# A 5x5 depthwise convolution by patches on four column tiles in plain float32, in place of banded 128x128 contractions split into high and low halves

**Profiler page.** How to read it: one execution, slowest core, us unless ns; L and a number is a source line. 1 busy time by engine, 2 the same in 40 slices (tenths; PEclk the granted TensorE clock), 3 DMA queues, 4 the chain that set the end, 5 groups by cost and what they waited for, 6 DMA issues and landing times. The chain is left out here.

```text
span 1402.0 us, 41556 instructions
## 1 busy us (share of the span) xinstructions
PE 1306.5 (93%) x14567; PEld 1136.4 (81%) x14567; DVE 1214.8 (87%) x2357; ACT 869.8 (62%) x1551; POOL 414.2 (30%) x375
## 2 busy tenths in 40 slices
PE   4999999999995999999999999999999989999998
PEld 3888888888875988999889998899988975666665
DVE  4877877877876999999999999999999967888887
ACT  3666666666654866668666686666866634454544
POOL 3444344444331111011111111101111005666666
PEclk8999999999998999999999999999999999999999
DMA  5466767677678878766777667876678343777774
GB/s 140 145 202 218 223 193 223 195 226 217 196 215 228 186 181 203 186 157 158 185 201 188 158 157 184 201 189 157 158 182 200 94 145 119 212 216 212 214 215 137
DMA packets 266239, 259.94 MB, mean 185 GB/s; under 512 B 13920, under 2 KB 227168, under 8 KB 260064
## 3 DMA queue, kind: packets, MB, share of 16 engines
q1 hardware_dynamic: 266208, 259.54, 67.3%
HBM read 158.82 MB, written 100.66 MB: 185 GB/s over the span
## 5 line engine op out<-in xcount | busy, mean ns | idle before, releaser
L730 PE MATMUL ps_dw<-raw_hi,hankel_hi 128*128 128x256 f32 x1152 | 348.1, 302 | 23.0 <-DVE raw_lo L895 9.6
L732 PE MATMUL ps_dw<-raw_hi,hankel_lo 128*128 128x256 f32 x1152 | 332.1, 288 | 0.0
L731 PE MATMUL ps_dw<-raw_lo,hankel_hi 128*128 128x256 f32 x1152 | 331.7, 288 | 0.0
L730 PEld LDWEIGHTS ps_dw<-raw_hi,hankel_hi 128*128 128x128 f32 x1152 | 220.7, 192 | 32.5 <-issue 32.3
L895 DVE TENSOR_TENSOR raw_lo<-raw_stage,raw_hi 128x256 fp32r<-128x256 f32 x384 | 233.9, 655 | 12.3 <-ACT raw_hi L833 7.4
L833 ACT CAST raw_hi<-raw_stage 128x512 fp32r<-128x512 f32 x192 | 228.1, 1189 | 9.6 <-DMA raw_stage<-raw_qkv 9.6
L731 PEld LDWEIGHTS ps_dw<-raw_lo,hankel_hi 128*128 128x128 f32 x1152 | 220.7, 192 | 0.0
L732 PEld LDWEIGHTS ps_dw<-raw_hi,hankel_lo 128*128 128x128 f32 x1152 | 220.3, 191 | 0.0
L1184 POOL TENSOR_TENSOR q_scaled_lo<-q_scaled,q_scaled_hi 128x512 fp32r<-128x512 f32 x128 | 161.1, 1280 | 130.3 <-ACT q_scaled_hi L1151 130.3
L891 DVE TENSOR_TENSOR hankel_lo<-hankel,hankel_hi 128x768 fp32r<-128x768 f32 x192 | 186.2, 970 | 8.3 <-ACT hankel_hi L828 8.2
L828 ACT CAST hankel_hi<-hankel 128x768 fp32r<-128x768 f32 x192 | 161.1, 840 | 4.4 <-DVE dw_v L965 3.4
(11 more groups left out here) (161 smaller groups left out, 2949.5 us busy)
## 6 DMA issues: line engine op xcount, KB each, us to landing
raw_stage<-raw_qkv SPq DMA_DIRECT2D x48, 1024.0 KB, 8.7
raw_qkv<-raw_stage SPq DMA_DIRECT2D x45, 1024.0 KB, 5.4
hankel<-in_taps SPq DMA_DIRECT2D x96, 292.0 KB, 5.8
hankel<-in_taps SPq DMA_DIRECT2D x96, 290.0 KB, 6.6
x_in<-in_x SPq DMA_DIRECT2D x64, 256.0 KB, 3.1
x_steps<-x SPq DMA_DIRECT2D x64, 256.0 KB, 2.1
q_aggregated<-raw_stage SPq DMA_DIRECT2D x256, 64.0 KB, 2.0
raw_stage<-q_aggregated SPq DMA_DIRECT2D x64, 256.0 KB, 3.4
```

The source lines that it names most:

```text
L730: pe.matmul(out, hankel_hi[k][:, c, at], raw_hi[k][:, c, :, tiles], start=m == 0, stop=False)
L731: pe.matmul(out, hankel_hi[k][:, c, at], raw_lo[k][:, c, :, tiles], start=False, stop=False)
L732: mm = pe.matmul(out, hankel_lo[k][:, c, at], raw_hi[k][:, c, :, tiles], start=False, stop=m == 2)
```

**Timings so far.**

- time, median of 3 runs: 1403.25 us (1401.36 to 1407.21)
- the profiled execution: 1403.78 us; span in the trace 1402.0 us
- busy share of the span: PE 93%, PEld 81%, DVE 87%, ACT 62%, POOL 30%
- convolution matmuls (L730 to L732): 3 x 1152, first start at 436.9 us, last at 1134.7 us
- raw_lo (L895), 128x256: x384, 655 ns each
- raw_hi (L833), 128x512: x192, 1189 ns each
- hankel_lo (L891), 128x768: x192, 970 ns each
- dw_v out of PSUM (L922), 128x256: x128, 682 ns each
- slab of a group (raw_stage<-raw_qkv): x48, 1024.0 KB
- taps of a group (hankel<-in_taps): x192, 292.0 or 290.0 KB, four of them a group
- q to HBM (q_aggregated<-raw_stage): x256, 64.0 KB

**Computes.**

```python
# x: (8, 128, 64, 64) float32
# 1. attention along image rows, with a residual
q = einsum('bchw,oc->bhwo', x, wq) + bq        # k, v alike
attn = softmax(einsum('bhqc,bhkc->bhqk', q, k) * scale)
x = x + transpose(einsum('bhqk,bhkc->bhqc', attn, v)) * Wp
# 2. multi-scale linear attention
qkv = einsum('oc,bchw->bohw', w_qkv, x)        # 384 channels = 48 groups of 8
dw  = depthwise 5x5 convolution of qkv, zero padding of 2
agg = einsum('goi,bgihw->bgohw', w_pw, dw.reshape(B, 48, 8, H, W))
ms  = concatenate([qkv, agg], axis=1)          # 32 heads of q, k, v, 8 channels each
q, k = relu(q), relu(k); v padded with a column of ones
kv  = einsum('bhnd,bhne->bhde', k, v)          # per image and head
out = einsum('bhnd,bhde->bhne', q, kv);  att = out[..., :-1] / (out[..., -1:] + 1e-15)
return x + batchnorm(einsum('oc,bchw->bohw', w_proj, att))
```

**Change tried.** The raw slabs get another order: a step of `phase_a` is now eight image rows of one of the images, and steps run through the images band by band, so that a partition of a slab holds a pixel of a block of 8x16 pixels. In `phase_b` no operand of the convolution is split. A patch of 12 rows by 8 columns of pixels (64 lanes for the core, 64 for the rows above and below, including its side columns) fills the 128 partitions of `window`, four such patches side by side; one plain float32 matmul for each of them, 128 rows deep and 32 outputs wide over 256 columns, writes its own quarter of PSUM's partitions. So a channel takes four matmuls of 32 outputs. `window` is loaded for each group by 4 core loads and 6 side loads from SyncE and 8 edge loads from ScalarE, out of the same slabs; lanes beyond the image are zeroed once. `kv_part` becomes 32-wide as well, for all images in one bank. The sums of the first scale stay in PSUM over all of `phase_a`. q goes to HBM in 4 stores a head, from ScalarE's queue, and `phase_c` reads it step by step.

```diff
-TAPS_ROW = 4 * P
+BR, BC = 8, 16
+BLOCKS = W // BC
+TAP = 5
+ROW = TILES * D
+RUN = D * 4
+BAND = 2 * SET_TILES * D
+PAIR_ROWS = 2 * BR
...
 def load_taps(sp, args, keep, h, s):
-    for first in range(0, P, QUADRANT):
-        left, right = max(0, TAPS_FIRST - (first + QUADRANT - 1)), min(3 * P, TAPS_END - first)
-        sp.dma_start(keep["hankel"][s][first:first + QUADRANT, :, left:right],
-                     bass.AP(args["taps"].tensor, (s * HEADS + h) * D * TAPS_ROW + first + left,
-                             [[1, QUADRANT], [TAPS_ROW, D], [1, right - left]])).then_inc(keep["taps_loaded"][s], 16)
+    sp.dma_start(keep["bands"][s][:], args["bands"][bass.ds(s * HEADS + h, 1), :, :].rearrange("g p t -> (g p) t")).then_inc(keep["taps_loaded"][s], 16)
...
-                    act.copy(x1_hi[:, jb % 2, :], x1[:, jb, :]).then_inc(x1_hi_done, 1)
+                    act.copy(blocked(x1_hi[:, jb % 2, :]), by_row(x1[:, jb, :])).then_inc(x1_hi_done, 1)
...
-            copy(stage[:, bass.ds(at, STAGE)].rearrange("p (g t d) -> p g t d", g=GROUPS, d=D)[:, :, STEP_TILES * jc + t, :],
+            copy(stage[:, bass.ds(at, STAGE)].rearrange("p (g t d i) -> p g t d i", g=GROUPS, t=BLOCKS, i=UNROLL)[:, :, t, :, jc],
                  src[:, 0:QKV].rearrange("p (g d) -> p g d", d=D))
...
+        def load_core(sp, h, s):
+            for g, skip, pairs in ((1, 0, 4), (2, 0, 4), (3, 0, 3), (0, 1, 3)):
+                row = (2 * g - 1 + skip) * PAIR_ROWS
+                sp.dma_start(window[s][half(g, skip * PAIR_ROWS, pairs * PAIR_ROWS), g, :],
+                             raw_rows(raw_dram, h, s, row, 0, [[ROW, pairs * PAIR_ROWS], [1, ROW]])).then_inc(core_loaded[s], 16)
+        def load_edges(act, h, s):
+            for g, skip, pairs in ((1, 0, 4), (2, 0, 4), (3, 0, 3), (0, 1, 3)):
+                for side, row, to, frm in ((0, 0, 0, BAND), (1, PAIR_ROWS - 4, BAND, 0)):
+                    act.dma_start(window[s][edge(g, side, 4 * skip, 4 * pairs), g, to:to + ROW - BAND],
+                                  raw_rows(raw_dram, h, s, (2 * g - 1 + skip) * PAIR_ROWS + row, frm,
+                                           [[PAIR_ROWS * ROW, pairs], [ROW, 4], [1, ROW - BAND]])).then_inc(edge_loaded[s], 16)
+        def load_sides(sp, h, s):
+            for g, pair, row, to, frm in ((0, 0, P - PAIR_ROWS, RUN, 0), (3, 3, 0, 0, RUN)):
+                runs = window[s][:, g, :].rearrange("p (i t) -> p i t", i=SETS)[:, :, to:to + 3 * RUN]
+                sp.dma_start(runs[half(g, pair * PAIR_ROWS, PAIR_ROWS)],
+                             raw_rows(raw_dram, h, s, row, frm, [[ROW, PAIR_ROWS], [4 * RUN, SETS], [1, 3 * RUN]])).then_inc(side_loaded[s], 16)
+                for side, first, at, move in ((0, 0, 0, BAND), (1, PAIR_ROWS - 4, 2, -BAND)):
+                    sp.dma_start(runs[edge(g, side, 4 * pair, 4), at:at + SETS - 2, :],
+                                 raw_rows(raw_dram, h, s, row + first, frm + at * 4 * RUN + move,
+                                          [[ROW, 4], [4 * RUN, SETS - 2], [1, 3 * RUN]])).then_inc(side_loaded[s], 16)
...
             def convolve(h, s, k):
-                pe.wait_ge(taps_lo_done, pair + 1)
-                pe.wait_ge(raw_lo_done, pair + 1)
+                if k == 0:
+                    pe.wait_ge(taps_loaded[s], 16 * (h + 1))
+                    pe.wait_ge(core_loaded[s], 16 * CORE_LOADS * (h + 1))
+                    pe.wait_ge(edge_loaded[s], 16 * EDGE_LOADS * (h + 1))
+                    pe.wait_ge(side_loaded[s], 16 * SIDE_LOADS * (h + 1))
...
                 for c in range(2):
-                    for m in range(3):
-                        pe.matmul(out, hankel_hi[k][:, c, at], raw_hi[k][:, c, :, tiles], start=m == 0, stop=False)
-                        pe.matmul(out, hankel_hi[k][:, c, at], raw_lo[k][:, c, :, tiles], start=False, stop=False)
-                        mm = pe.matmul(out, hankel_lo[k][:, c, at], raw_hi[k][:, c, :, tiles], start=False, stop=m == 2)
+                    d = 2 * k + c
+                    for g in range(QUADS):
+                        pixels = window[s][:, g, :].rearrange("p (i c t) -> p i c t", c=D, t=4)[:, :, d, :]
+                        at = (2 * d + g % 2) * QUADRANT
+                        mm = pe.matmul(ps_dw[k % 2][g * QUADRANT:(g + 1) * QUADRANT, c, :], bands[s][:, at:at + QUADRANT],
+                                       pixels, start=True, stop=True)
...
-                for b in range(first, end):
-                    for half in range(2):
-                        mm = pe.matmul(ps_kv[i % 2][:, (b - first) * KV:(b - first + 1) * KV], k_agg[:, 2 * b + half, :],
-                                       dw_v[:, 2 * b + half, :], start=half == 0, stop=half == 1)
+                for it in [-1, *range(SETS), SETS]:
+                    for g in range(QUADS):
+                        rows = slice(g * QUADRANT, (g + 1) * QUADRANT)
+                        at = it * SET_TILES + 4 * g
+                        if within(it, SETS):
+                            pe.matmul(ps_kv[0][rows, it % 2 * 4 * KVE:(it % 2 + 1) * 4 * KVE], k_agg[:, it, rows],
+                                      dw_v[:, :, at:at + 4], start=False, stop=False)
+                        else:
+                            mm = pe.matmul(ps_kv[0][rows, 0:B * KVE], keep["consts"][:, ZERO:ZERO + QUADRANT],
+                                           keep["consts"][:, 0:B * KVE], start=it < 0, stop=it > 0)
...
-                act.copy(hankel_hi[k][:], hankel[s][:, 2 * k:2 * k + 2, :]).then_inc(taps_hi_done, 1)
...
-                act.copy(raw_hi[k][:, :, :, 1:1 + BATCH_TILES],
-                         raw[s][:, :, 2 * k:2 * k + 2].rearrange("p (b t) c -> p c b t", b=B)).then_inc(raw_hi_done, 1)
...
+                        for i in range(UNROLL):
+                            src = q_agg[i * QUADRANT:(i + 1) * QUADRANT, :, :]
+                            dst = bass.AP(qa_dram[:].tensor, (i * C + h * D) * STEP, [[P, QUADRANT], [UNROLL * C * STEP, SETS], [1, P]])
+                            act.dma_start(dst, src).then_inc(q_stored, 16)
...
+                        if past(n, 1):
+                            act.wait_ge(dw_mm, PAIRS * n)
+                        load_edges(act, hl, sl)
...
-                dve.tensor_tensor(hankel_lo[k][:], hankel[s][:, 2 * k:2 * k + 2, :], hankel_hi[k][:].bitcast(F32),
-                                  ALU.subtract).then_inc(taps_lo_done, 1)
...
-                    sub = dve.tensor_tensor(raw_lo[k][:, c, :, 1:1 + BATCH_TILES],
-                                            raw[s][:, :, 2 * k + c].rearrange("p (b t) -> p b t", b=B),
-                                            raw_hi[k][:, c, :, 1:1 + BATCH_TILES].bitcast(F32), ALU.subtract)
...
+            for s in range(KINDS):
+                dve.memset(window[s][:, 0:2, :], 0.0).then_inc(window_zeroed[s], 1)
...
-                        hi, lo = qs_hi[:, jp % 4, s, :], qs_lo[:, jp % 4, s, :]
+                        hi, lo = (by_row(half[:, jp % 4, s, :]) if s else half[:, jp % 4, s, :] for half in (qs_hi, qs_lo))
```

More of the change, by code:

```diff
@@ L404, in slot, with kv_zero @@
                     project(c, jc, 2)
-            for j in range(UNROLL):
-                slot(0, j)
-            with pe.Fori(1, SETS) as it:
-                for j in range(UNROLL):
-                    slot(it, j)
+            def kv_zero(start):
+                for g in range(QUADS):
+                    rows = slice(g * QUADRANT, (g + 1) * QUADRANT)
+                    mm = pe.matmul(ps_kv[rows, 0:B * KVQ], keep["consts"][:, ZERO:ZERO + QUADRANT], keep["consts"][:, 0:B * KVQ],
+                                   start=start, stop=not start)
+                return mm
+            kv_zero(True)
+            for it in range(2):
+                for j in range(UNROLL):
+                    slot(it, j, it)
+            with pe.Fori(1, SETS // 2) as r:
+                for odd in range(2):
+                    for j in range(UNROLL):
+                        slot(2 * r + odd, j, odd)
             for j in range(3):
-                slot(SETS, j)
+                slot(SETS, j, 0)
+            kv_zero(False).then_inc(kv_mm, 1)
         def tile_out(eng, copy, relu, c, ic, jc, t, done):
@@ L615, in phase_b @@
         taps_loaded = keep["taps_loaded"]
+        core_loaded = [sem(f"core_loaded{s}") for s in range(KINDS)]
+        edge_loaded, side_loaded = ([sem(f"{name}_loaded{s}") for s in range(KINDS)] for name in ("edge", "side"))
+        window_zeroed = [sem(f"window_zeroed{s}") for s in range(KINDS)]
         q_stored = sem("q_stored")
[L617 to L620, removed]
+        ones_set = sem("ones_set")
+        pw_ready = sem("pw_ready")
         dw_mm, dw_out = sem("dw_mm"), sem("dw_out")
@@ L705, in group @@
                     else:
-                        pool.tensor_tensor(pw[s][:], tiles, weights, ALU.mult).then_inc(pw_ready, 1)
+                        product(pw[s]).then_inc(pw_ready, 1)
```

(39 more changed lines are left out.)

300 lines of the change are left out of this document (132 added, 168 removed).

**Predicted.** Phase B was taken as paced by TensorE, VectorE just behind, and by DMA after the change (79 to 141 us less). 1403 - 110 + 20 = 1313 us, leaned up to 1322, range 1250 to 1400.

**Outcome.** Change in run time: +41.5%.

The changed kernel takes 1987.67 us (median of 4 runs, 1977.66 to 1989.88) where the kernel before takes 1402.51 us in the same sessions: a ratio of 1.4149, 95% interval 1.4091 to 1.4208. The forecast was 1322 us, faster; the kernel is slower by 585 us.

The account below looks back on a forecast made before the run.

Parts of the forecast that it names:

- the rate of the loads: Phase B: estimated 350 GB/s for 2.64 MB, 203 for the rest; a group takes 10.2 us, up to 11.5.
- What bounds phase B before, TensorE with VectorE just behind: Phase B before the change: in 100 us TensorE is busy 95.59 us with 760 matmuls, VectorE 97.69 us.
- TensorE's new work, 221 us for the convolution and 450 us in all: Phase B: 384 x 8 records at 72 ns, 221 us; 214 us less, thinner k-against-v contraction some 30 more, about 450 left.
- uneven loads leave engines idle: Whole kernel: the reason for leaning a little higher than the sum, from 1313 to 1322 us.
- DMA as the new pace: Phase B: DMA sets the pace; 48 groups 490 to 552 us plus q 67 us, 557 to 619 us in all.
- Phase A, 10 us for the scattered writes: Phase A: scattered writes cost about 10 us, as TensorE (96.32) leaves little room and VectorE (80.06) becomes slower.
- Zeroing and first load, 10 us: Before the first convolution: zeroing and the longer first load cost about 10 us.
- The way to a slower kernel: Short runs, uneven loads and scattered stage writes hold DMA at 230 GB/s: 169 MB take 735 us, whole 1460; slower 0.14.

**Why the prediction was wrong.**

The main cause is the shape of the new loads. They write 64, 48, 16, 12 or 4 of SBUF's 128 partitions, and those of the edges run on only 3 or 4 of the 16 DMA engines. About the same 3.2 MB for each of the 48 groups of channels, loaded over 128 partitions, brought the kernel from 1987.67 to 1305.97 us. The step of the forecast that failed is the rate of the loads, put at 350 GB/s for every long row.

**What bounds phase B before, TensorE with VectorE just behind: nearly right.** From the first convolution to the last TensorE was busy for 661 of 698 us, and VectorE for 678: VectorE was the fuller of the two, and TensorE's waits there were ended by VectorE (about 45 us), hardly ever the other way round (under 2 us). As the change takes work from both, nothing in the sum hangs on it.

**TensorE's new work, 221 us for the convolution and 450 us in all: right, a little too high.** Sixteen 32-wide records of 256 columns take 1.00 us, 62 ns each, so the convolution needs 384 x 8 x 0.062 = 190 us at the high clock. With every load over 128 partitions and issued by SyncE, and with plain strides in the other two stages, TensorE was busy for 413.8 us between the first and the last convolution, a stretch of 470.7 us, 227 us less than before the change. So the idea holds for TensorE. Whether it can be had is open: that kernel has other pixels in its window than the convolution needs, and no run here loads the right ones at that rate.

**The rate of the loads: wrong, and this is the main cause.** The forecast took 350 GB/s for the long rows, from a stretch of 386 GB/s, and so 10.2 to 11.5 us for a group of 3.2 MB, 11.6 to 12.9 with the stores of q. The group took 1157.0 / 48 = 24.1 us. The 386 GB/s were those of a load that writes 128 rows into 128 partitions of SBUF; the new loads write 64 or 48 of them (core), 16 or 12 (edges), or 4 (sides). The same 2.64 MB of a group, as loads of 128 partitions instead of partial ones, brought the whole from 1987.67 to 1410.17 us, and the 0.3 MB of sides in that form to 1305.97 us. So the shape of the loads is worth 682 us, more than the 585 us that were lost, because the change saves time elsewhere. With all loads over 128 partitions a group took 10.3 us, stores of q included: 344 GB/s were moved, so that the forecast's rate is right for the shape that it was read from.

In these two runs the number of loads fell as well (12 to 3, and 6 to 1). For the long loads it is not the cause, since the rate of a single load can be read while nothing else long is under way. With the core loaded in one load of 128 rows and one of 96, the first moves 430 GB/s and the second, into 96 partitions, 238 GB/s, with all engines full in both. In the changed kernel, the core loads can be seen while no edge load runs, and edge loads while no core load does (from:to us, busy us of PE, PEld, DVE, ACT and POOL, granted clock, DMA share, GB/s):

```profile
620.00:625.00 5.00, 5.00 (x194) 4.01 (x196) 1.79 (x4) 0.60 (x1) 0.40 (x1) 1.00 1.00 220
...
631.00:634.00 3.00, 2.46 (x14) 1.11 (x18) 0.69 (x1) 0.22 (x1) 0.00 (x0) 0.50 0.26 105
```

The core loads move 220 GB/s with the engines full, the edge loads 105 GB/s with a quarter of them. For the sides, 104 us, number and shape stay unseparated. No run sets the rows read apart from the partitions written; but the loads of 128 and of 96 rows both read consecutive rows of the same slab, which speaks for the partitions.

The shape has two parts. An edge load reads 4 (or 3) blocks of 4 rows, and kept 4 (or 3) of the 16 DMA engines busy: a share of 0.25 and 90 GB/s for microseconds on end. The Trainium skill says why, in "DMA: Bandwidth & Descriptors", section "Why a DMA increments its semaphore by 16 and not by 1": the number of engines is the largest, up to 16, that divides the slowest dimension of both access patterns. The trace agrees: the outer dimensions of 4 and 3 blocks go with a share of 0.25, 4 of 16 engines. But with 16 or 12 engines for the same bytes (consecutive rows) the time fell only to 1856.65 us: every engine was busy, share 0.98, and moved 161 GB/s, the edge packets taking 679 ns for 279. So the second part is how many partitions the bytes land in. The Trainium skill, "SBUF — State Buffer", section "Door 1: The DMA port swizzle (why `[64,N]` ≈ `[32,N]`)", has DMA reach SBUF through 16 ports of 8 partitions each, 64 adjacent partitions reaching only 8 of them and 16 only 4, and gives 196 GB/s for 64 partitions and 104 for 16 at 1 MiB. The trace agrees: 8192 bytes in 631 ns on 16 engines are 208 GB/s for the loads of 64 and 48 partitions, and 7168 bytes in 279 ns on 4 engines are 103 GB/s for the edges into 16. By that page's 196 GB/s the 1.8 MB of core loads of a group are an estimated 9 us, where the forecast's rate gives 5.

Mending one part alone gives little: with the edges spread over the engines the kernel gains 131 us, with the core in loads of 128 and 96 partitions 164 us, with both 259 us (1728.58 us). Only with the edges over 128 partitions too did the packets get fast. That slow packets of one load hold the engines for the others fits this, and is not shown by itself.

The forecast did say that uneven loads leave engines idle, and gave it 9 us (1313 to 1322). Spreading the edges alone was worth 131 us, and the partitions written were not in the sum.

**DMA as the new pace: right.** What it does to TensorE's clock was not in the forecast: the mean granted clock was 0.65 in phase B (between 1000 and 1200 us). A stop of 20 us was followed by matmuls at 1.2 GHz, 1.87 us for what takes 1.00 us. With every load over 128 partitions the clock was 0.94, so it is a consequence of the waits.

**ScalarE as an issuer of DMAs: not in the forecast, small.** It stood up to 15 us in issuing the stores of q, and TensorE waited 304 us for its copies. With all transfers issued by SyncE the whole took 1937.96 us, 50 us less; TensorE now waited 629 us for the loads where it had waited 342.

**Phase A, 10 us for the scattered writes: about right for the writes, and the larger cost missed.** Phase A lost 58 us. The strided copy into the stage takes 856 ns where it took 552 and 475; with plain writes phase A ended 7 us earlier than in the changed kernel, 6 to 14 us earlier than in the six other runs with the same phase A. TensorE's loop had been made twice as long, 8 steps a pass, so that each image has its own columns of the sums, and this had no term in the forecast: with 4 steps a pass, the same instructions and only the place of the sums changed, phase A ended 46 us earlier (438.5 for 484.9 us), and the instruction loads of 16384 bytes in the whole run fell from 80 to 19.

**Zeroing and first load, 10 us: 37 us.** From phase A's last sums to the first convolution it took 46.8 us in place of 9.8. Zeroing is the small part: the first loads were issued 6 us after phase A, and the last buffer was zeroed 15 us after it. The rest is the same slow loads; with all of them over 128 partitions and issued by SyncE the stretch took 16.9 us.

**Phase C: not in the forecast, 32 us.** The projection reads the second scale's q in pairs of elements, because of the new order of pixels. Its matmuls of 512 columns take 0.43 us from start to start, against 0.23 us read in order, 192 of them; in order the stretch from the last convolution to the end was 262.8 us for 299.3.

**The way to a slower kernel: named in part.** The forecast named uneven loads, short runs and scattered writes, at 230 GB/s and 1460 us, and gave a slower kernel 0.14. Uneven loads were a part of it; the number of partitions written was not among its causes, and the DMA moved 144 GB/s.

**What to carry to other kernels.**

A DMA rate read from a profile holds for the shape of the load it was read from: before it is used for a new load, compare how many partitions that one writes and how many rows its outer dimension has, not only the length of its rows. When TensorE's work shrinks, count first the bytes of a group, and how many partitions each of its loads writes; here the same 3.2 MB a group cost 24.1 us in partial loads and 10.3 us in loads over 128 partitions. A time measured with the wrong pixels in place shows what the loads cost; it is not a faster kernel. And a longer unrolled loop can have a price of its own: look for stops that only "issue" ends, once a pass.

**What the runs showed that was not expected.**

- Sixteen busy DMA engines are no sign of a good rate: share 0.98 with 161 GB/s, and share 0.93 with 344 GB/s, for nearly the same bytes in other shapes.
- Spreading an edge load over 4 times as many engines made its packets 2.4 times as slow (279 to 679 ns) where its partitions stayed the same 16 or 12.
- A load into 96 partitions (16 to 111) moved 238 GB/s, the one into 128 partitions just before it 430 GB/s, with packets of the same 8192 bytes on full engines.
- 0.3 MB of side loads, six a group into 4 and 16 partitions, cost 104 us over 48 groups against one load over 128, 2.2 us a group, where DMA set the pace.
- With a TensorE loop of 8 steps there were 67 instruction loads of 16384 bytes in phase A, spread over all of it, with one of 4 steps 6; the longer loop cost some 6.6 us a pass (46 us over 7 passes).
- A moving operand of 512 fp32r elements read out of order, in pairs 8 bytes long, took 0.43 us a matmul in place of 0.23.
